# A routed FFN behind a conditioned layer on Trainium2: host-side layouts, a new start order, and the weight splits shared differently between GpSimd and VectorE

**Trace summary.** How to read it: one execution, slowest core, us unless ns; L and a number is a source line. 1 busy time by engine, 2 the same in 40 slices (tenths; PEclk the granted TensorE clock), 3 DMA queues, 4 the chain that set the end, 5 groups by cost and what they waited for, 6 DMA issues and landing times.

```text
span 429.0 us, 10175 instructions
## 1 busy us (share of the span) xinstructions
PE 374.9 (87%) x3025; PEld 368.4 (86%) x3026; DVE 252.3 (59%) x549; ACT 230.8 (54%) x453; POOL 180.0 (42%) x116
## 2 busy tenths in 40 slices
PE   6499999999997766999995969999899999999750
PEld 5399999999987666999895969999899999999750
DVE  4064767657857236662979797554966653375520
ACT  4344566656531074765462736787677776556200
POOL 2063422235335133155576856226483222455061
PEclk9687999999998996999996988999999999999995
DMA  6694514221413590445453634354243333412142
GB/s 194 176 396 134 197 39 145 92 76 51 140 62 114 141 251 21 139 84 116 137 157 114 171 99 75 62 112 110 98 69 68 62 62 71 114 38 27 15 49 25
DMA packets 33756, 46.14 MB, mean 108 GB/s; under 512 B 2776, under 2 KB 30112, under 8 KB 33568
## 3 DMA queue, kind: packets, MB, share of 16 engines
q1 hardware_dynamic: 25472, 35.69, 27.1%
q0 software_dynamic: 7584, 9.85, 13.4%
q10 hardware_dynamic: 672, 0.24, 0.4%
HBM read 32.28 MB, written 15.59 MB: 112 GB/s over the span
## 4 chain that ended last, share of the span: by engine, by line
PE 69%; issue 8%; DVE 7%; POOL 5%; SPq 3%; DMA 2%; ACT 2%; POOLq 1%; DVEq 1%; ACTq 0%
PE yps L473 30%; PE hps L453 27%; PE rL L453 6%; PE xps L482 3%; DVE hT L848 3%; POOL w1s L372 2%; SPq L242 2%; POOL out_rows L399 1%; PE yps L589 1%; PE hps L589 1%; DMA cbias<-in_L_cond_experts_b 1%; POOL w1s L369 1%; DMA out_rows<-ysb,yidx 1%; POOL out_rows L434 1%; ACT xT L725 1%
## 5 line engine op out<-in xcount | busy, mean ns | idle before, releaser
L848 DVE TENSOR_TENSOR hT<-g,hT 128x384 fp32r<-128x384 f32 (+1 forms) x200 | 141.4, 739 | 47.2 <-ACT hT L736 33.6
L736 ACT ACTIVATE hT<-g 128x384 fp32r<-128x384 f32 (+1 forms) x200 | 97.2, 490 | 52.6 <-PE yps L473 51.3
L730 ACT ACTIVATE g<-hps,biasT 128x384 f32<-128x384 f32 (+1 forms) x166 | 88.8, 539 | 61.9 <-PE hps L453 42.2
L399 POOL DMA_INDIRECT out_rows<-ysb,yidx x39 | 72.1, 1849 | 107.6 <-DVE yidx L1080 100.6
L453 PE MATMUL hps<-xT,w1s 128*128 (+1 forms) x612 | 96.1, 308 | 16.9 <-POOL w1s L372 7.0
L473 PE MATMUL yps<-w2s,hT 128*128 x864 | 107.1, 284 | 0.0
L453 PEld LDWEIGHTS hps<-xT,w1s 128*128 128x128 f32 x612 | 88.2, 197 | 19.4 <-issue 15.9
L473 PEld LDWEIGHTS yps<-w2s,hT 128*128 128x128 f32 x864 | 104.4, 190 | 0.0
L843 DVE TENSOR_TENSOR xT<-xps,xT 128x768 f32 (+2 forms) x26 | 22.7, 872 | 62.0 <-ACT xT L725 61.9
L453 PE MATMUL hps<-xT,fc1T 128*128 128x256 f32 x384 | 58.4, 293 | 0.4 <-ACT g L730 0.4
L473 PE MATMUL yps<-fc2T,hT 128*128 (+1 forms) x384 | 57.4, 291 | 1.5 <-DVE rows L871 1.5
(11 more groups left out here) (131 smaller groups left out, 250.6 us busy)
## 6 DMA issues: line engine op xcount, KB each, us to landing
raw<-in_L_ffn_W SPq DMA_DIRECT2D x16, 1024.0 KB, 5.5
xu<-expert_rows SPq DMA_DIRECT2D x18, 397.5 KB, 3.7
expert_rows<-fill SPq DMA_DIRECT2D x8, 397.5 KB, 5.3
xu<-in_x SPq DMA_DIRECT2D x8, 256.0 KB, 2.8
raw<-in_L_cond_fc_w SPq DMA_DIRECT2D x3, 512.0 KB, 5.8
b2bc<-in_L_ffn_b SPq DMA_DIRECT2D x1, 1024.0 KB, 13.4
out_rows<-ysb,yidx POOLq DMA_INDIRECT x39, 4.1
raw<-in_L_cond_fc_w SPq DMA_DIRECT2D x2, 256.0 KB, 3.5
```

The lines of the kernel that those rows point to most:

```text
L399: pool.indirect_dma_start(out[:, :], bass.IndirectOffsetOnAxis(ap=yidx[:, j:j + 1], axis=0), ysb[:, j, :], None, compute_op=ALU.add).then_ ...
L730: nc.scalar.activation(g[:, c, 0:n_rows], bank[:, 0:n_rows], func, bias=bias).then_inc(gelu_done, 1)
L736: nc.scalar.activation(hT[:, 0, c, 0:n_rows], g[:, c, 0:n_rows], ACT.Copy).then_inc(hhi_done, 1)
L848: nc.vector.tensor_tensor(hT[:, 1, c, 0:n_rows], g[:, c, 0:n_rows], hT[:, 0, c, 0:n_rows].bitcast(F32), ALU.subtract).then_inc(hsplit_done, 1)
```

**Timings so far.**

| quantity | value |
|---|---|
| time, median of 3 runs | 432.61 us (431.59 to 438.44) |
| profiled execution, its own time | 430.64 us |
| its span in the trace | 429.0 us |
| busy: PE / PEld | 374.9 (87%) / 368.4 (86%) us |
| busy: DVE / ACT / POOL | 252.3 (59%) / 230.8 (54%) / 180.0 (42%) us |
| chain that ended last | PE 69%, issue 8%, DVE 7%, POOL 5%, SPq 3% |
| granted TensorE clock, mean | 0.938 of full speed |

**Reference program.**

```python
h = gelu_erf(einsum('bnd,hd->bnh', x, fc1_w) + fc1_b)
c = concat([einsum('bnh,sh->bns', h, fc2_w) + fc2_b,
            einsum('bnh,bph->bnp', h, experts_w[indices]) + experts_b[indices][:, None]], -1)
xt = c.reshape(2048, 256)
G, I = top_k(sigmoid(xt @ Wg), 2)
h = gelu(einsum('nd,edf->enf', xt, W1) + b1[:, None, :])
y = einsum('enf,efd->end', h, W2) + b2[:, None, :]
combine = zeros((2048, 8)).at[arange(2048)[:, None], I].add(G)
return x + einsum('ne,end->nd', combine, y).reshape(x.shape)
```

**Patch.** The host now hands over `x` transposed, `fc1_w` transposed, `fc2_w` and `experts_w` with the hidden axis first, and the biases and `Wg` in the order in which they lie on chip. The products with an identity for these are gone; tokens and weights are split from SBUF. The first loads are issued from both ScalarE's and SyncE's queues, the high parts of half of `fc1` and of `fc2` are made by GpSimd, and TensorE runs the first two units as all of stage 1 of both, then stage 2 of unit 0. GpSimd rounds `W1` and `W2` and subtracts nothing; VectorE takes both remainders (`lo_w1`, `lo_w2`), at fixed places in its order. GpSimd's order of rounds and row additions within an expert changes too.

```diff
+        xin = [xu[:, :, :].rearrange("p j r -> p (j r)")[:, 0:KD * UNIT].rearrange("p (k n) -> p k n", k=KD), xin1]
...
+        QH = HID // 4
+        FC1_PARTS, SETUP = 4, 4 + 4
+        ON_ACT = 2
+        FC2_ORDER = (0, 1, 2, 4, 3, 5)
+        def fc1_part(h, n):
+            return fc1T[:, h, :, n * QH:(n + 1) * QH], fc1raw[:, :, n * QH:(n + 1) * QH]
...
-            def load_x(v):
-                wait_past(sp, tr_done, v)
-                sp.dma_start(xu[:, 0:J, 0:D],
-                             x_rows[bass.ds(v * UNIT, UNIT)].rearrange("(j p) d -> p j d", p=P)
-                             ).then_inc(x_landed, 16)
-            fc1_rows = fc1_w.rearrange("(c p) d -> p c d", p=P)
-            sp.dma_start(fc1raw[:, 0:C // 2, :], fc1_rows[:, 0:C // 2, :]).then_inc(fc1_landed[0], 16)
-            load_x(0)
-            sp.dma_start(fc1raw[:, C // 2:C, :], fc1_rows[:, C // 2:C, :]).then_inc(fc1_landed[1], 16)
-            sp.dma_start(fc2raw[:, 0, :], fc2_w[0:P, :]).then_inc(fc2_landed[0], 16)
+            def load_x(v, q):
+                wait_past(sp, xlo_done, v - 1)
+                sp.dma_start(xin[q][:, :, :], x_t.rearrange("(k p) n -> p k n", p=P)[:, :, bass.ds(v * UNIT, UNIT)]
+                             ).then_inc(xin_landed[q], 16)
+            load_x(0, 0)
+            load_x(1, 1)
+            which = [sp.value_load(itok[0:1, b:b + 1], min_val=0, max_val=NCOND - 1) for b in range(B)]
             for b in range(B):
-                which = sp.value_load(itok[0:1, b:b + 1], min_val=0, max_val=NCOND - 1)
+                sp.dma_start(expin[b], exp_t[bass.ds(which[b], 1)].rearrange("a p c q -> (a p) c q")
+                             ).then_inc(expin_landed[b], 16)
+                if b == 0:
+                    sp.dma_start(fc2raw[:, 0, :], fc2_w[0:P, :]).then_inc(fc2_landed[0], 16)
                 sp.dma_start(fc2raw[0:SHARED - P, 1 + b, :], fc2_w[P:SHARED, :]).then_inc(fc2_landed[b], 16)
                 sp.dma_start(fc2raw[SHARED - P:P, 1 + b, :],
-                             exp_w[bass.ds(which, 1)].rearrange("a q h -> (a q) h")).then_inc(fc2_landed[b], 16)
+                             exp_w[bass.ds(which[b], 1)].rearrange("a q h -> (a q) h")).then_inc(fc2_landed[b], 16)
+                sp.dma_start(cbcol[P - PART:P, b, 1:2], exp_b[bass.ds(which[b], 1), :].rearrange("a q -> q a")
+                             ).then_inc(cbcol_landed, 16)
+                sp.dma_start(cbcol[:, b, 0:1], fc2_b[0:P].unsqueeze(1)).then_inc(cbcol_landed, 16)
+                sp.dma_start(cbcol[0:SHARED - P, b, 1:2], fc2_b[P:SHARED].unsqueeze(1)).then_inc(cbcol_landed, 16)
+            for b in range(B):
                 sp.dma_start(cbias[:, b, SHARED:D],
-                             exp_b[bass.ds(which, 1), :].rearrange("a q -> (a q)").partition_broadcast(P)
+                             exp_b[bass.ds(which[b], 1), :].rearrange("a q -> (a q)").partition_broadcast(P)
                              ).then_inc(bias_landed, 16)
-            load_x(1)
+                sp.dma_start(cbias[:, b, 0:SHARED], fc2_b.partition_broadcast(P)).then_inc(bias_landed, 16)
...
-            sp.wait_ge(set_tr, 2 * KD)
+            sp.wait_ge(set_lo, FC1_PARTS)
             load_raw(0, 0)
-            sp.wait_ge(fc2_landed[1], 32)
+            load_x(2, 0)
+            load_x(3, 1)
+            sp.wait_ge(fold_mm, 7)
+            load_raw(0, 1)
+            sp.wait_ge(set_lo, FC1_PARTS + 6)
+            sp.dma_start(b2bc[:, :, :], b2.partition_broadcast(P)).then_inc(b2_landed, 16)
+            load_x(4, 0)
+            load_raw(1, 0)
             sp.dma_start(out[0:N], x_rows).then_inc(out_set, 16)
             sp.wait_ge(fill_ready, 2)
             sp.dma_start(out[N:N + WIDE].rearrange("(j p) d -> p j d", p=P), fill[:, :, 0:D]).then_inc(out_set, 16)
-            sp.dma_start(b2bc[:, :, :], b2.partition_broadcast(P)).then_inc(b2_landed, 16)
-            load_x(2)
-            load_raw(1, 0)
-            load_x(3)
-            sp.wait_ge(fold_mm, 7)
-            load_raw(0, 1)
+            load_x(5, 1)
+            load_raw(1, 1)
+            for v in range(6, NV):
+                load_x(v, v % 2)
             load_raw(2, 0)
-            for v in range(4, 6):
-                load_x(v)
-            load_raw(1, 1)
-            with sp.Fori(6, NV) as v:
-                load_x(v)
             load_raw(2, 1)
...
-            def split(e, m, s):
-                hi, lo = ((w1s[s][:, h].rearrange("p k f -> p (k f)") for h in range(2)) if m == 0 else
-                          (w2s[:, s, h].rearrange("p c d -> p (c d)") for h in range(2)))
+            def round_w(e, m, s):
+                hi = (w1s[s][:, 0].rearrange("p k f -> p (k f)") if m == 0 else
+                      w2s[:, s, 0].rearrange("p c d -> p (c d)"))
                 hold(raw_landed[m], 16 * (e + 1))
                 nc.gpsimd.tensor_scalar(hi, wraw[m], 1.0, 0.0, ALU.mult, ALU.add).then_inc(w_hi[m], 1)
-                if m == 0:
-                    hold(w_hi[0], e + 1)
-                    nc.gpsimd.tensor_tensor(lo, wraw[0], hi.bitcast(F32), ALU.subtract).then_inc(w_ready[0], 1)
-            split(0, 0, 0)
-            split(1, 0, 1)
-            split(0, 1, 0)
+            def setup_hi2(parts, landed):
+                hold(landed, 16)
+                nc.gpsimd.tensor_scalar(parts[0], parts[1], 1.0, 0.0, ALU.mult, ALU.add).then_inc(set_hi2, 1)
+            for n in range(ON_ACT, FC1_PARTS):
+                setup_hi2(fc1_part(0, n), fc1_landed[n])
+            for n, landed in enumerate((fc2in_landed, fc2in_landed, fc2in_landed, expin_landed[0], fc2in_landed,
+                                        expin_landed[1])):
+                setup_hi2(fc2_part(0, n), landed)
+            round_w(0, 0, 0)
+            round_w(0, 1, 0)
...
-            with pool.Fori(0, 4, 2) as v:
-                for q in range(2):
-                    scatter(v + q, q)
-            split(1, 1, 1)
+            for v in range(2):
+                scatter(v, v)
+            round_w(1, 0, 1)
+            round_w(1, 1, 1)
+            for v in range(2, 4):
+                scatter(v, v - 2)
...
+            def next_w1(e, after, s):
+                hold(s1_done, C * NV + C * after)
+                round_w(e, 0, s)
+            def during(e, s, more=True):
                 lo = pool.value_load(first_i[0:1, bass.ds(e, 1)], min_val=1, max_val=MAXU)
                 hi = pool.value_load(first_i[0:1, bass.ds(e + 1, 1)], min_val=1, max_val=MAXU)
-                if s is not None:
-                    for m, used in enumerate((s1_done, s2_done)):
-                        hold(used, C * NV + C * lo)
-                        split(e + 1, m, s)
-                add_unit(lo - 1, JW)
+                def next_w2():
+                    if s is not None:
+                        hold(s2_done, C * NV + C * lo)
+                        round_w(e + 1, 1, s)
                 with pool.If(hi - lo > 1):
+                    next_w2()
+                    add_unit(lo - 1, JW)
                     with pool.Fori(lo, hi - 1) as i:
                         add_unit(i)
+                    if more:
+                        next_w1(e + 2, hi, 1 - s)
                 with pool.Else():
-                    pool.nop()
+                    if more:
+                        next_w1(e + 2, hi, 1 - s)
+                    next_w2()
+                    add_unit(lo - 1, JW)
+            next_w1(2, end0, 0)
...
+            def first_units():
+                for c in range(C):
+                    if c % 2 == 0:
+                        pe.wait_ge(set_lo, c // 2 + 1)
+                    stage1(0, c, fc1T, 0)
+                for c in range(C):
+                    stage1(1, c, fc1T, 1)
+                    if c < 4:
+                        fold_router(c // 2, c % 2)
+                    if c == 4:
+                        fold_bias()
+                    if c == 6:
+                        pe.wait_ge(fold_step, 3)
+                    if c >= 6:
+                        fold_router(2, c - 6)
+                pe.wait_ge(set_lo, SETUP)
+                pe.wait_ge(fold_ready, 1)
+                for c in range(C):
+                    stage2(0, c, fc2_of(0), DL)
...
-            keep_clock(3)
-            pe.wait_ge(ident_ready, 1)
-            for h in range(2):
-                pe.wait_ge(fc1_landed[h], 16)
-                for k in range(KD):
-                    turn_setup([fc1raw[:, 4 * h + t, k * P:(k + 1) * P] for t in range(4)])
-                if h == 0:
-                    turn_x(0)
-            pe.wait_ge(small_landed, 64)
-            nc.tensor.transpose(rL[:, 0:C + E * C], brow[:, :], ident[0:C + E * C, 0:C + E * C]).then_inc(bias_tr, 1)
-            pe.wait_ge(set_lo, KD)
-            cond_body(0, 0, back=False, route=False)
-            cond_body(1, 1, route=False)
-            pe.wait_ge(set_lo, groups)
+            nc.tensor.matmul(rL[:, UNIT:WIDE], ones[:, :], ones[:, :], start=True, stop=True)
```

(207 more changed lines are left out.)

64 lines of the change are left out of this document (16 added, 48 removed).

**Effect.** Run time went down by 5.6%.

The changed kernel takes 412.45 us, median of 10 runs (406.24 to 413.32). The kernel before, on the same chips, takes 435.74 us (431.59 to 443.22). The ratio, over the runs that were not in a slower state of the chip, is 0.944, with a 95% interval of 0.936 to 0.951. The execution profiled after took 412.2 us, with a span of 410.4 us, against 429.0 us before. The two medians lie 23.3 us apart and the two spans only 18.6 us, as the execution profiled before was one of the faster ones (430.64 us).

| stretch | before | after | saved |
|---|---|---|---|
| start to the first product of unit 2 | 49.99 | 45.28 | 4.7 |
| from there to the first expert product | 101.20 | 103.10 | -1.9 |
| from there to the end | 277.81 | 262.02 | 15.8 |

A forecast was written before the change was run, and what follows sets the result against it. TensorE was taken to bound the kernel wherever its products run back to back; the change acts elsewhere and on its transposes. Savings of 16 + 3 + 11 = 30 us of 432.6 gave 402 us, range 391 to 414 us.

The forecast's parts named there:

- Start: Before unit 2: without transposes, first product near 7 us, 10 us allowed for delays, unit 2 begins near 34 us; 16 us saved.
- Remaining condition units: Condition units after the start: five groups of transposes lost, 4 us, less 1 us for VectorE's two W1 remainders.
- Experts: Expert stage: 9 us of TensorE's 13.4 us waits back, 3 us of low-clock products, less 1 us for VectorE: 11 us.
- The feared loss: Experts: in-order VectorE waits for GpSimd's rounds, holding up remainders; with tiny bias loads delaying first units, 428 us.

**Why the prediction was right in its direction and range, and wrong in all three terms.**

The expert stage gave most of the measured gain, 15.8 of the 18.6 us between the two traces. Its main cause, as far as it is shown, is that GpSimd no longer subtracts `W1`: with that subtraction alone put back, about 4.6 us each time, the expert stage rose by 11.4 us and the kernel took 422.95 us against 412.45 us. The subtraction costs time by two routes. It lengthens GpSimd's own part of a chain in which TensorE waits for VectorE and VectorE, in order, for GpSimd; the longest wait of the put-back kernel, 8.48 us, came that way. And it keeps VectorE out while it runs. How the 11.4 us divide between the two was not isolated.

The forecast was 402 us with a range of 391 to 414 us. The terms 16, 3 and 11 us came out as 4.7, -1.9 and 15.8 us. Without the 4.8 us by which the experts exceeded theirs, the time would have been about 417 us, so that the range holds it is in part luck.

- *Start, forecast to save 16 us: failed.* The step was "Unit 2 then begins near 34 us", with 10 us allowed for landing the weights and the other delays. It began at 45.3 us in the trace and saved 4.7 us. The first condition product was near its forecast (8.1 us, against 7 us). What the forecast missed is that ScalarE's rounding of unit 2's tokens stands ahead of unit 1's GELUs in program order, while SyncE issues those tokens behind a 1 MB load. ScalarE idled 6.8 us, TensorE lost 4.4 us, and the next products ran at a granted clock of 0.50. With only the order of those two loads exchanged, unit 2 began at 34.8 us and the kernel took 401.07 us. The missing time was a late load in front of an engine that works in order.
- *Remaining condition units, forecast to save 4 us in transposes less 1 us for VectorE: the net saving was absent.* Undisturbed units shrank from 12.3 to 11.7 us, as the missing transposes should make them. But GpSimd now makes two roundings back to back inside unit 4, VectorE's 0.29 us product took 4.57 us beside them, and the unit lasted 15.4 us. The forecast charged VectorE for its own new subtraction and nothing for GpSimd's rounding. When the roundings were cut in pieces and so lasted 5.95 us in place of 3.8 us, that product took 5.75 us and the unit 16.8 us: the hole follows the roundings. The whole stretch from unit 2 to the first expert product, which also holds the routing table, came out 1.9 us longer; 1.3 us of this lie behind stage 1 of the last unit, and their cause stays open.
- *Experts, forecast to save 11 us: the direction was right, the size too small, and most of the wait it started from was not the subtraction's.* They saved 15.8 us. TensorE's idle time there fell by 10.5 us, against 9 us forecast, and its busy time by 5.3 us, against 3 us, since fewer waits left it at the lower clock. But the forecast took its 9 us from a wait of 7.0 us behind GpSimd's subtraction and 6.4 us put down to issue. Of the 7.0 us, 4.9 us stayed, and 5.0 us with the subtraction back on GpSimd, where TensorE went on while that subtraction was still running. A wait of 4.35 us ahead of another unit became 0.59 us; it was 0.50 us with the subtraction back on GpSimd too, so it goes with GpSimd's new order or its earlier rounding. Which of these two it is was not isolated. Two more waits, 3.5 us together, came where GpSimd did keep VectorE out: eight hidden remainders took 12.70 us beside its rounding, subtraction and rounding, and 3.83 us where nothing stood in their way. These are gone.
- *The feared loss did not come, but it was near.* It was that VectorE, in order, waits for GpSimd's roundings ahead of every expert. VectorE's remainder of `W1`, 2.29 us each, and these waits were cheaper than the subtraction they replaced: VectorE's busy time in the experts fell from 164.8 to 152.1 us, and the mean of its hidden remainders over the whole kernel from 739 to 555 ns. At the products where it showed most, TensorE waited 0.76 us for VectorE; with the subtraction back on GpSimd it waited 8.48 us there, and with the roundings cut in pieces 4.76 us.

The Trainium skill, on the page "SBUF — State Buffer", section "SBUF: two separate sides", says that VectorE and GpSimd share one port pair, that a VectorE operation with two SBUF inputs competes for it against a GpSimd operation that reads SBUF, and that the first to start holds it for its whole instruction. The trace before agrees: VectorE's remainder of 128x256, 0.42 us otherwise, took 3.63 us beside a subtraction of 4.56 us that had begun first, and ended 0.28 us behind it. At one place the traces go further than one instruction: a product waited 4.57 us beside two roundings and 5.75 us across sixteen short ones, so a series of GpSimd instructions acted as one there. Among other such pieces three scalings by VectorE took only 1.17 us, against 4.03 us beside whole roundings. What decides between the two stays open.

**What to carry to other kernels.**

Where two engines stall each other, count all the time in which GpSimd reads operands, not only its costliest operation, and keep its bulk work out of stretches in which VectorE is on the path. Where one of them also waits for the other in program order, follow that chain to its end before the stall is named as the cause; a stretched operation in front of a longer wait costs nothing. A wait that the profile puts down to an operation is worth testing: here most of one stayed when the operation was gone. When a load's consumer works in order, look at what stands behind that consumer: a small load that the next stage needs early belongs ahead of a large one that it needs late. A saving at the start is only kept if TensorE stays busy through it, since the products behind a hole also cost more.

**What the runs showed of the hardware.**

- Cutting a rounding of 128x2048 into eight instructions raised it from 1.92 to 2.98 us on GpSimd, about 0.15 us for each instruction more (1.06 us over 7). A product of VectorE with two inputs in SBUF waited out sixteen such pieces (5.75 us), while three scalings of 128x256 at another place got in between pieces (1.17 us, against 4.03 us beside whole roundings).
- Across a wait between GpSimd's instructions VectorE got in; this was seen once and not tried by itself. With the subtraction back on GpSimd, 0.18 us lay between rounding and subtraction, and VectorE's product that had stood behind the rounding ended there:

```profile
70.39 2.71 DVE L875 TENSOR_TENSOR same<-same,earlier 128x128 f32<-128x128 f32 x1
71.03 1.92 POOL L385 TENSOR_SCALAR w1s<-raw 128x2048 fp32r<-128x2048 f32 x1
73.13 4.66 POOL L389 TENSOR_TENSOR w1s<-raw,w1s 128x2048 fp32r<-128x2048 f32 x1 [0.18 <-POOL w1s L385]
73.13 0.29 DVE L877 TENSOR_TENSOR above<-above,same 128x128 f32<-128x128 f32 x1
```

- A load of 256 KB issued right behind one of 1 MB on the same queue was there after 9.9 us, and after 7.6 us in two other kernels with the same order; issued right ahead of it, after 5.4 us.
